# Expert results scattered to tokens' rows as each expert ends, with slots cut into tiles of 128 and 32

## The diff under test

Each expert's 160 slots are now a head of 128 rows and a tail of 32, and the tails of four experts make one tile of 128; in the table all heads stand first. The tails are loaded as one tile and then seven at once, the heads one by one. The down product of the head is one tile; the four tails' products are formed together with the fourth expert, each in its own 32 columns of the array. The scattered row carries, beside the token's 128 values, its four expert numbers and four row numbers in a new table, y_rows, with one row for each token and choice. From these VectorE finds for each slot where its result belongs (name_rows), and POOL scatters each expert's results there as soon as they are copied out of PSUM (return_rows, 40 indirect DMAs). The results of a batch then lie in order, and SyncE loads them with one plain DMA. The table y_rows is cleared once more at the start (2 MB). The shared expert's down product moves behind the experts. The loops over experts are written out, with constant waits.

```diff
@@ -28,7 +28,13 @@
     EG = NE // NG
     K0 = 4
     CAP = int(NB * S / NE * K0 * 1.25)
-    HCAP = CAP // 2
+
+    HEAD = P
+    TAIL = CAP - HEAD
+    GRP = P // TAIL
+    NGRP = NE // GRP
+    W = D + 2 * K0
+    NROW = NB * S * K0
     HT = HID // P
     RING = 16
     XRING = 8
...
-        slots_in = nc.dram_tensor("slots_in", (NE * CAP, D), f32, kind="Internal").ap()
-        slots_out = nc.dram_tensor("slots_out", (NE * CAP, D), f32, kind="Internal").ap()
+        slots_in = nc.dram_tensor("slots_in", (NE * CAP, W), f32, kind="Internal").ap()
+        y_rows = nc.dram_tensor("y_rows", (NROW, D), f32, kind="Internal").ap()
...
@@ -101,7 +108,11 @@
         mv = sb("mv", [P, CT + XT, 2])
         ve = sb("ve", [P, CT + XT])
         rstd = sb("rstd", [P, CT + XT])
-        h_tok = sb("h_tok", [P, XT, D])
+
+        h_rows = sb("h_rows", [P, XT, W])
+        h_tok = h_rows[:, :, 0:D]
+        top_f = h_rows[:, :, D:D + K0]
+        NONE = 2.0 * NROW
...
-        dest_out = sb("dest_out", [P, XT, K0], u32)
+        own_v = sb("own_v", [P, GRP + 1, K0])
+        own_f = sb("own_f", [P, GRP + 1])
+        dest_y = [sb(f"dest_y{i}", [P, GRP + 1], u32) for i in range(3)]
...
@@ -248,8 +265,10 @@
...
-        y_stored = [sem(f"y_stored{r}") for r in range(4)]
-        gathered = [sem(f"gathered{t}") for t in range(XT)]
+        y_stored = [sem(f"y_stored{r}") for r in range(3)]
+        xt_slot = [sem(f"xt_slot{r}") for r in range(2)]
+        ids_ready = sem("ids_ready")
+        gathered = [sem(f"gathered{b}") for b in range(NB)]
...
@@ -341,28 +360,29 @@
 
             sp.wait_ge(consts_ready, 9)
             sp.dma_start(slots_in.rearrange("(p a) d -> p a d", p=P),
-                         zero_row[:, :].unsqueeze(1).broadcast_to([P, NE * CAP // P, D])) \
+                         zero_row[:, :].unsqueeze(1).broadcast_to([P, NE * CAP // P, W])) \
+                .then_inc(slots_cleared, 16)
+            sp.dma_start(y_rows.rearrange("(p a) d -> p a d", p=P),
+                         zero_row[:, 0:D].unsqueeze(1).broadcast_to([P, NROW // P, D])) \
                 .then_inc(slots_cleared, 16)
...
-            def load_slots(e, r):
-                sp.dma_start(xe[r][:, :, :],
-                             slots_in[bass.ds(e * CAP, CAP), :].rearrange("(c p) d -> p c d", p=HCAP)) \
-                    .then_inc(x_slot[r], 16)
-
-            def store_y(e, k):
-                sp.wait_ge(y_evac, e + 1)
-                sp.dma_start(slots_out[bass.ds(e * CAP, CAP), :].rearrange("(c p) d -> p c d", p=HCAP),
-                             ye[k % 4][:, :, :]).then_inc(y_stored[k % 4], 16)
+            def load_head(e):
+                sp.dma_start(xe[e % XRING], slots_in[e * HEAD:(e + 1) * HEAD, :]).then_inc(x_slot[e % XRING], 16)
+
+            def load_tails(lo, hi):
+
+                sp.dma_start(spare2[:, lo * W:hi * W].rearrange("p (g w) -> p g w", w=W),
+                             slots_in.rearrange("(g p) w -> p g w", p=P)[:, NE + lo:NE + hi, :]).then_inc(xt_slot[min(lo, 1)], 16)
...
             sp.wait_ge(scattered, 16 * XT * K0)
-            for r in range(XRING):
-                load_slots(r, r)
-            with sp.Fori(0, NE // RING - 1) as q:
-                e0 = RING * q
-                for k in range(RING):
-                    sp.wait_ge(y_filled, e0 + k + 1)
-                    load_weights(e0 + RING + k, k)
-                    load_down(e0 + RING + k, k)
-                    load_slots(e0 + XRING + k, k % XRING)
-                    store_y(e0 + k, k)
-            for e in range(NE - RING, NE - XRING):
-                sp.wait_ge(y_filled, e + 1)
-                load_slots(e + XRING, e % XRING)
-                store_y(e, e)
-            for e in range(NE - XRING, NE):
-                store_y(e, e)
...
-            for r in range(4):
-                load_pair(r, r)
+            load_tails(0, 1)
+            for e in range(XRING):
+                load_head(e)
+                if e == GRP - 1:
+                    load_tails(1, NGRP)
+            for e in range(NE):
+                sp.wait_ge(y_filled, e + 1)
+                if e + RING < NE:
+                    load_weights(e + RING, e % RING)
+                if e + XRING < NE:
+                    load_head(e + XRING)
+                if e % GRP == GRP - 1:
+
+                    if e + RING < NE:
+                        for i in range(e - GRP + 1, e + 1):
+                            load_down(i + RING, i % RING)
+                if e == RING + GRP + 3:
+                    for i in range(4):
+                        load_pair(i, i)
+            for i in range(3):
+                sp.wait_ge(y_stored[i], 16 * (GRP + 1) * len(range(i, NGRP, 3)))
+            for b in range(NB):
+                sp.dma_start(yg[:, QT * b:QT * (b + 1), :, :].rearrange("p t k d -> p t (k d)"),
+                             y_rows.rearrange("(t p k) d -> p t (k d)", p=P, k=K0)[:, QT * b:QT * (b + 1), :]) \
+                    .then_inc(gathered[b], 16)
+
             with sp.Fori(0, PR // 4 - 1) as q:
...
+            link(g.iota(h_rows[:, :, D + K0:W], pattern=[[P * K0, XT], [1, K0]], base=-int(NONE),
+                        channel_multiplier=K0, allow_small_or_imprecise_dtypes=True))
+            for i in range(GRP):
+                link(g.iota(tail_e[i * TAIL:(i + 1) * TAIL, :], pattern=[[GRP, NGRP]], base=i, channel_multiplier=0,
+                            allow_small_or_imprecise_dtypes=True))
...
-                    in_=h_tok[:, t, :], in_offset=None,
+                    in_=h_rows[:, t, :], in_offset=None,
...
@@ -612,26 +644,27 @@
                     .then_inc(consts_ready, 1)
 
             pool.wait_ge(consts_ready, 13)
-            for r in range(4):
-                pool.wait_ge(y_stored[r], 16 * NE // 4)
-            def gather(t):
-                for k in range(K0):
-                    g.indirect_dma_start(
-                        out=yg[:, t, k, :], out_offset=None, in_=slots_out[:, :],
-                        in_offset=bass.IndirectOffsetOnAxis(ap=dest_out[:, t, k:k + 1], axis=0),
-                        bounds_check=NE * CAP - 1, oob_is_err=False).then_inc(gathered[t], 16)
-
-
+
+            def return_rows(g_, i):
+                g.indirect_dma_start(
+                    out=y_rows[:, :],
+                    out_offset=bass.IndirectOffsetOnAxis(ap=dest_y[g_ % 3][:, i:i + 1], axis=0),
+                    in_=ye[g_ % 3][:, i, :], in_offset=None,
+                    bounds_check=NROW - 1, oob_is_err=False).then_inc(y_stored[g_ % 3], 16)
+
+            for e in range(NE):
+                if e % GRP == 0:
+                    pool.wait_ge(ids_ready, e // GRP + 1)
+                pool.wait_ge(y_evac, e + 1)
+                return_rows(e // GRP, e % GRP)
+                if e % GRP == GRP - 1:
+                    return_rows(e // GRP, GRP)
 
             for r in range(NB + 3):
-                if r < NB:
-                    gather(QT * r)
                 if 0 <= r - 1 < NB:
                     ln_pow(1, r - 1)
                 if r >= 3:
                     ln_pow(2, r - 3)
-                if r < NB:
-                    gather(QT * r + 1)
 
...
+            pe.wait_ge(kv1_kept, 8)
             pe.wait_ge(sh_mul, 4)
-            pe.wait_ge(kv1_kept, 8)
...
+            def turn_rows(e):
+
+                if e % GRP == 0:
+                    pe.wait_ge(xt_slot[min(e, 1)], 16)
+                pe.wait_ge(x_slot[e % XRING], 16 * (e // XRING + 1))
+                if e >= 2:
+                    pe.wait_ge(xeT_done, e - 1)
+                if e % GRP == 0:
+                    t.transpose(PS[:, e % 2, P:2 * P], xt[e // GRP][:, 0:D], ident[:, :])
+                t.transpose(PS[:, e % 2, 0:P], xe[e % XRING][:, 0:D], ident[:, :]).then_inc(t_filled, 1)
+
+            def widen(e):
+                pe.wait_ge(xeT_done, e + 1)
+                pe.wait_ge(w_slot[e % RING], 48 * (e // RING + 1))
+                if e >= 2:
+                    pe.wait_ge(he_done, e - 1)
+                for a, w in enumerate((w_g[e % RING], w_u[e % RING])):
+                    for j in range(HT):
+                        last = t.matmul(PS[:, 2 + 2 * a + e % 2, j * CAP:(j + 1) * CAP],
+                                        w[:, j * P:(j + 1) * P], xeT[e // GRP % 2][:, e % GRP, :],
+                                        start=True, stop=True)
+                last.then_inc(gu_filled, 1)
+
+            def narrow(e):
+                pe.wait_ge(he_done, e + 1)
+                if e >= 2:
+                    pe.wait_ge(y_evac, e - 1)
+                for j in range(HT):
+                    last = t.matmul(PS[:, 6 + e % 2, 0:D], heT[e % 8][:, j, 0:HEAD], w_d[e % RING][:, j, :],
+                                    start=(j == 0), stop=(j == HT - 1))
+                if e % GRP == GRP - 1:
+
+                    for j in range(HT):
+                        for i in range(GRP):
+                            ei = e - GRP + 1 + i
```

(231 more changed lines are left out.)

## What the kernel has to compute

```python
shared = silu(xf @ sg) * (xf @ su) @ sd
# masked: scores of the experts in each token's best 4 of 8 groups
top_scores, top_idx = jax.lax.top_k(masked, K)
gates = softmax(top_scores)
capacity = int(N / E * K * 1.25)                       # 160
pos = jnp.cumsum(onehot, axis=0)[jnp.arange(N * K), flat_e] - 1
keep = pos < capacity
buf = zeros((E + 1, capacity, d)).at[e_s, p_s].set(xf[tok])[:E]
h = silu(einsum('ecd,edh->ech', buf, wg)) * einsum('ecd,edh->ech', buf, wu)
out_e = einsum('ech,ehd->ecd', h, wd)
gathered = out_e[flat_e, minimum(pos, capacity - 1)]
routed = zeros_like(xf).at[tok].add(gathered * (flat_g * keep)[:, None])
return shared + routed
# then: x = x + relu(scores1(layernorm(x), ctx) @ vp), batch by batch (4 x 256 tokens)
```

## The kernel as it stood

| what | value |
| --- | --- |
| median of 3 runs | 756.82 us (755.25 to 757.03) |
| the profiled execution | 755.44 us, span 753.7 us |
| busy in the span | PE 669.5 us, DVE 477.4, POOL 408.5, ACT 339.6 |
| mean granted clock of TensorE | 0.957 of full speed |
| the shared expert's down product (L970), ahead of the experts | 3.84 us from 487.71 |
| issue of the first eight loads of slots (L358) | from 488.45 us |
| first and last expert matmul | 492.33 us, 562.57 us |
| first gather (L619) on POOL; then one each | 565.65 us; 1.30 us |
| the slots' clearing, 2,560 KB | 11.8 us from issue to landing |
| last stage's routing logits (L1887) | 634.96 us |

### One profiled run, no edit

How to read it: one execution, slowest core, us unless ns; L and a number is a source line. 1 busy time by engine, 2 the same in 40 slices (tenths; PEclk the granted TensorE clock), 3 DMA queues, 4 the chain that set the end, 5 groups by cost and what they waited for, 6 DMA issues and landing times.

```text
span 753.7 us, 13644 instructions
## 1 busy us (share of the span) xinstructions
PE 669.5 (89%) x4911; PEld 480.8 (64%) x4911; DVE 477.4 (63%) x943; ACT 339.6 (45%) x696; POOL 408.5 (54%) x408
## 2 busy tenths in 40 slices
PE   3799999999999999999999999899980657799996
PEld 2576666676767677676776755499980444556564
DVE  3588887767888777887677975334332355344544
ACT  1465665746656556665566653233320213222221
POOL 4578878667776878877798756430007750000000
PEclk9899999999999999999999999999995688899999
DMA  8800000000000000000000003457723100011110
GB/s 260 252 28 1 1 2 2 1 1 3 1 1 1 9 5 10 5 5 1 10 5 3 6 1 112 133 154 224 191 51 78 50 21 1 1 32 32 34 29 28
DMA packets 55784, 33.61 MB, mean 45 GB/s; under 512 B 13841, under 2 KB 54280, under 8 KB 55594
## 3 DMA queue, kind: packets, MB, share of 16 engines
q1 hardware_dynamic: 51722, 28.53, 13.5%
q0 software_dynamic: 2048, 3.28, 1.6%
q10 hardware_dynamic: 1952, 0.99, 0.6%
HBM read 25.83 MB, written 7.86 MB: 45 GB/s over the span
## 4 chain that ended last, share of the span: by engine, by line
PE 70%; DVE 13%; POOL 6%; issue 5%; DMA 3%; ACT 1%; SPq 1%; ACTq 1%; POOLq 0%; DVEq 0%
PE PS L778 10%; PE PS L765 9%; PE PS L698 6%; PE PS L711 5%; PE PS L721 4%; PE PS L1100 4%; PE PS L734 4%; PE PS L1087 4%; PE PS L1090 4%; PE PS L998 3%; POOL oT L619 3%; DVE part_max L1515 3%; PE PS L759 3%; PE PS L1008 3%; PE PS L787 2%
## 5 line engine op out<-in xcount | busy, mean ns | idle before, releaser
L1515 DVE TENSOR_REDUCE part_max<-PS 128x2 f32<-128x768 f32 x128 | 122.0, 954 | 46.9 <-PE PS L734 46.2
L506 POOL TENSOR_TENSOR p_sum<-p_sum,pT_all 128x512 f32<-128x512 f32 x94 | 120.0, 1277 | 36.8 <-ACT pT_all L1257 33.4
L492 POOL TENSOR_TENSOR rk<-ssm,neg_half 128x8 f32<-128x8 f32 x64 | 112.0, 1750 | 5.3
L1257 ACT ACTIVATE pT_all<-PS,mask_bias 128x512 f32<-128x512 f32 x128 | 85.1, 690 | 55.8 <-PE PS L765 55.8
L765 PE MATMUL PS<-qT,kT 64*128 64x256 f32 x768 | 99.8, 379 | 0.0
L778 PE MATMUL PS<-pT_all,v_cur 128*64 128x256 f32 x768 | 93.5, 384 | 0.0
L765 PEld LDWEIGHTS PS<-qT,kT 64*128 64x128 f32 x768 | 74.7, 191 | 9.6
L619 POOL DMA_INDIRECT oT<-slots_out,dest_out x32 | 33.0, 1032 | 77.7 <-DMA slots_out<-actT 68.6
L698 PE MATMUL PS<-w_qkv,actT 128*128 128x128 f32 x512 | 69.3, 280 | 1.7 <-DVE actT L1471 1.7
L778 PEld LDWEIGHTS PS<-pT_all,v_cur 128*64 128x64 f32 x768 | 49.6, 137 | 24.3 <-issue 5.7
L698 PEld LDWEIGHTS PS<-w_qkv,actT 128*128 128x128 f32 x512 | 63.9, 196 | 2.0 <-issue 2.0
(11 more groups left out here) (227 smaller groups left out, 1196.4 us busy)
## 6 DMA issues: line engine op xcount, KB each, us to landing
slots_in<-zero_row SPq DMA_DIRECT2D x1, 2560.0 KB, 11.8
w_qkv<-slots_in SPq DMA_DIRECT2D x32, 80.0 KB, 2.2
slots_out<-actT SPq DMA_DIRECT2D x32, 80.0 KB, 2.0
w_g<-in_L_ffn_wg SPq DMA_DIRECT2D x16, 128.0 KB, 2.6
w_u<-in_L_ffn_wu SPq DMA_DIRECT2D x16, 128.0 KB, 2.8
oT<-in_L_ffn_wg SPq DMA_DIRECT2D x16, 128.0 KB, 2.4
oT<-in_L_ffn_wu SPq DMA_DIRECT2D x16, 128.0 KB, 2.4
ctxT<-in_L_ffn_wd SPq DMA_DIRECT2D x16, 128.0 KB, 2.9
```

What stands on the lines that cost most here:

```text
L492: g.tensor_tensor(rk[:, part], ssm[:, part], neg_half[:, 0:8], ALU.pow).then_inc(rk_done, 1)
L506: g.tensor_tensor(p_sum[n % 2][:, :, :], first[:, :, :], pT[c][:, :, :], ALU.add) \
L1257: s_.activation(pT[c][:, :, :], src, ACT.Exp, bias=mask_bias[:, tile_c:tile_c + 1]) \
L1515: v_.tensor_reduce(part_max[:, i // 2, i % 2, :], PS[:, bank:bank + 2, 0:NKEY // 2], AX.X, ALU.max) \
```

## On the chip

New time over old: 0.9662, so faster.

The changed kernel takes 730.82 us, the median of four runs (730.60 to 731.49), against 756.7 us before: 0.9662 of the time, 95% interval 0.965 to 0.9674, or 26 us less. Its profiled execution took 730.61 us, with a span of 728.9 us and a mean granted clock of 0.963.

The account below looks back on a forecast made before the run. PE was taken to set the experts' pace, and POOL's gathers to feed the combines behind them. Savings of 6.4, 1.3, 1.3 and 16 us sum to 25 us: 731 us, 8 times in 10 between 716 and 744.

Parts of the forecast that it names:

- The rounds behind the experts: Behind the experts: four rounds of about 7 us replace rounds of 11 us, 43 us become 27, 16 us less.
- The last two returns and one bulk load: Between experts and first combine: these take an estimated 8.5 us against 9.8, 1.3 us less.
- The experts' pace: Expert stage, set by PE: 2.15 to 1.95 us an expert, tails 0.25 us; 32 x 0.20 = 6.4 us less.
- The first transposes: Entry to the experts: shared down product (3.84 us) leaves, transposes then wait for loads of slots; about 1.3 us less.
- a risk to the pace: Experts: name_rows' waits for four head loads and POOL's returns stretch the pace to 3.0 us, 760 us; slower 0.03.

## Review

### Why the prediction came out right, and where two of its steps cancelled

The forecast was 731 us and the time is 730.82. The main cause is the fetch of the results. Before, 32 indirect gathers, one each 1.30 us on POOL, fed the combines, and the stretch from the first combine to the routing logits took 62.6 us. VectorE's sums waited 25.4 us for their data, 16.0 of them after the first sum. With the results already in the tokens' order, four plain loads fetch them, and the stretch takes 43.6 us with the same 28 us of VectorE. With the gathers alone put back into the changed kernel it took 753.2 us; with the gathers of the old kernel replaced by four plain loads, which leaves its results unordered, it took 735.3 us instead of 756.67. Of POOL's 40 returns of 0.97 us all but the last two begin under the experts, and POOL spends 13.8 us waiting for results. The last two are on the critical path: from the last expert matmul to the first combine it is 8.65 us, where the old kernel with its plain stores and the four plain loads had 6.0 (562.85 to 568.88).

Point by point:

- *The rounds behind the experts go from a pace set by POOL to one set by VectorE and the chain through TensorE; 16 us.* Right as to POOL, and a little too small. From the first combine to that of the last tile it was 41.2 us before (572.39 to 613.64); it is 23.4 after (565.11 to 588.5, the middle of the last batch's 3.06 us): 17.8 us less. Another 1.1 us comes by the logits, 18.9 in all. That VectorE and the chain through TensorE set the pace now is read from the trace only: they are busy 28.1 and 27.9 of the 43.6 us, TensorE at a mean clock of 0.78, and no run changed either.
- *The last two returns and one bulk load take 8.5 us, where the way to the first combine took 9.8.* Right: 8.65 us, from 556.46 to 565.11.
- *The experts' pace goes from 2.15 to 1.95 us, with 0.25 us for the tails.* Right in kind, too small: it is 1.85 us. The tails took 0.58 us for four experts, 0.14 each, and that 0.1 us is the miss. The estimate had taken the ratio seen with two column tiles; with four side by side it is better, 16 records in 0.58 us against 1.87 us when all four share one column tile, and that version took 741.31 us in all. The step's numbers also don't add up as written: the forecast has 1.04 us for the old down product's 8 records, of which half falls away, and 2.15 - 0.52 + 0.25 is 1.88, not 1.95. Counted from its start to the next matmul (501.99 to 502.86 us) the old down product took 0.87 us; half of that gives 1.96, about the forecast's pace, and with 0.14 for the tails about the measured one.
- *The first transposes come 1.3 us earlier, because the shared down product no longer stands ahead of them.* Half seen. They came 2.3 us earlier, but the first four experts then took 10.9 us. A later group takes 7.4. The first lacks one pair of gate and up products (1.09 us), two down products (0.44 each) and the tails' products (0.58), so an undisturbed one would take about 4.8, an estimate: some 6 us lost. This is the step that failed. The forecast named VectorE's name_rows ahead of the first product only as a risk to the pace, through its waits for loads; what held it was POOL. Operations of 0.21 us took up to 2.15 us while POOL masked a matrix. With the masking left out, which leaves a selection matrix of the last stage zero, the kernel took 728.69 us, 2.1 us less, and its first four experts 8.3 us.
- *The rest of that loss.* The old kernel kept PE at work with the shared down product until 491.6 us, and its granted clock was 1.00 from 492.3 to 497. In the new one PE idles 4.3 us before its first transposes, and its clock is 0.76 of full speed from 490 to 497 and 0.57 from 497 to 501. With the masking gone it is still 0.53 until 497 us. There two pairs of gate and up products, a transpose and a down product take 5.49 us (491.74 to 497.23), and the same work takes 2.73 us in a later group: 2.8 us, most of the 3.5 us (8.3 less 4.8) that are still missing. The rest lies ahead of them, where three transposes take 1.2 us (490.54 to 491.74) and not 0.33. The lower level is half the rate, 1.2 of 2.4 GHz. That the idle stretch lowers the clock is read from the order of events; no run filled the gap.
- The pace and the start cancel: together 7.7 us were forecast for the experts, and 6.1 came. Behind them 17.3 us were forecast, and 20.1 came by the logits; nothing was forecast from there on, and 1.4 us were lost. That these misses leave 24.8 us between the two spans beside a forecast of 25 is luck. (25.0 us off the 756.82 us measured before is 731.8 us; the forecast wrote 731.)
- From the logits to the end the changed kernel is slower by 1.4 us, 120.2 against 118.7. In the stretch of the last stage's transposes the granted clock is 0.72 (616 to 625 us) where it was 0.86 (642 to 651), and 16 records of small matmuls take 3.67 us instead of 2.05. Nothing in the change touches them; what moves the clock there stays open.

The rule about VectorE and POOL stands in the Trainium skill, page "SBUF — State Buffer", section "Who interferes with whom": a VectorE instruction with two SBUF inputs contends with a GpSimd instruction that reads SBUF, and not with one that only writes it. The trace agrees as to a POOL instruction that reads; no run here shows one that only writes beside such operations. The two-input operations of name_rows stood still under the masking, which reads and writes its matrix. The gate-up products and the copies out of PSUM of the old kernel, which have at most one input in SBUF, ran beside the same masking at 0.42 to 0.49 us, as they did later.

The Trainium skill, page "TensorEngine Tiling (Array Packing)", section "Key Properties", says that different tiles can load weights and multiply in parallel. The trace agrees with it for four tiles of 32 columns: 0.58 us against 1.87 us in one.

### What to carry to other kernels

Here a gather by 32 small indirect DMAs at the end of a stage set the pace of the pipeline that starts from it (32 x 1.30 = 41.6 us, and 41.2 us from the first combine to that of the last tile), and cost 21 to 22 us against four plain loads. Where each producer can name its results' destinations, indirect DMAs in the other direction (here 40) can hide under the producers' work, all but the last, and the consumer needs one plain load a batch. Before moving such work, look at what else runs on the engine that names the destinations and on POOL in the same microseconds, and at whether TensorE is left idle just ahead of the stage.

### What the runs showed that was not expected

- The return by scatter isn't free at its end: 8.65 us from the last expert matmul to the first combine, against 6.0 with plain stores and the same plain loads.
- A VectorE operation on 128x4 numbers, both in SBUF, took 2.15 us instead of 0.21 beside POOL's masking, and 0.22 us once that was gone.
- Four 32-column tiles side by side: 16 float32 records of 128 columns in 0.58 us, 36 ns each, against 117 ns each when all shared one column tile.
- Clearing a second table of 2 MB at the start took 18.9 us to land and delayed nothing that the trace shows: the last scatter of slots went out at 484.52 us, against 484.94 before.
